# A transformer layer on eight cores: projection weights summed in the first stage, exponents between P copies, normed tiles transposed one step later

**Profile.** The page is one execution under the profiler, slowest core; times in us unless marked ns, Lnnn a source line. Parts: engine busy times, 40 slices in busy tenths (PEclk is TensorE's granted clock), DMA queues, the critical chain, the costliest instruction groups (busy, mean ns, idle before and its releaser), DMA issues.

```text
span 2721.3 us, 33338 instructions; the slowest of 8 cores (2716.3 to 2721.3 us)
## 1 busy us (share of the span) xinstructions
PE 2631.2 (97%) x12448; PEld 1205.5 (44%) x12448; DVE 1391.8 (51%) x1675; ACT 668.3 (25%) x820; POOL 221.6 (8%) x420
## 2 busy tenths in 40 slices
PE   8999999688899999999999999999999999999996
PEld 3444444334444444444444444444444444444442
DVE  5634314645677778787777777777740111100112
ACT  4223112335433323233333333332310000100001
POOL 0000000000011111111111111111100000000000
PEclk9999999889999999999999999999999999999998
DMA  8744410333244444444444444444435322652221
GB/s 259 224 118 113 113 50 36 125 120 150 100 149 135 148 136 149 141 145 143 142 147 137 154 134 151 133 141 148 157 128 178 109 93 76 218 178 78 78 78 70
DMA packets 106976, 359.31 MB, mean 132 GB/s; under 512 B 12608, under 2 KB 12864, under 8 KB 98496
## 3 DMA queue, kind: packets, MB, share of 16 engines
q0 software_dynamic: 53760, 209.74, 24.3%
q1 hardware_dynamic: 52192, 147.08, 16.8%
q10 hardware_dynamic: 864, 0.35, 0.1%
HBM read 301.03 MB, written 56.10 MB: 131 GB/s over the span
## 4 chain that ended last, share of the span: by engine, by line
PE 92%; DVE 2%; DVEq 2%; ACT 2%; issue 1%; DMA 0%; ACTq 0%; SPq 0%
PE PSA L969 12%; PE PSA L970 12%; PE PSB L970 12%; PE PSB L969 12%; PE PSA L1008 6%; PE PSA L1007 6%; PE PSB L1007 6%; PE PSB L1008 6%; PE PSA L801 2%; PE PSA L803 2%; PE PSA L802 2%; PE PSB L812 2%; PE PSB L813 2%; PE PSB L811 2%; DVEq L720 2%
## 5 line engine op out<-in xcount | busy, mean ns | idle before, releaser
L392 ACT ACTIVATE QM<-QW 128x1024 f32<-128x1024 f32 x288 | 304.7, 1058 | 633.1 <-DVE WG L572 289.4
L570 DVE SCALAR_TENSOR_TENSOR QW<-QM,QW 128x1024 f32<-128x1024 f32 x288 | 352.9, 1225 | 22.9 <-issue 1.3
L969 PE MATMUL PSA<-XT,WG 128*128 128x512 bf16 x768 | 293.3, 382 | 6.4 <-DVE R L719 3.8
L970 PE MATMUL PSA<-XT,WG 128*128 128x512 bf16 x768 | 293.2, 382 | 0.0
L969 PE MATMUL PSA<-XT,WU 128*128 128x512 bf16 x768 | 291.1, 379 | 0.0
L970 PE MATMUL PSA<-XT,WU 128*128 128x512 bf16 x768 | 291.1, 379 | 0.0
L969 PE MATMUL PSB<-XT,WG 128*128 128x512 bf16 x768 | 291.1, 379 | 0.0
L970 PE MATMUL PSB<-XT,WG 128*128 128x512 bf16 x768 | 291.1, 379 | 0.0
L969 PE MATMUL PSB<-XT,WU 128*128 128x512 bf16 x768 | 291.1, 379 | 0.0
L970 PE MATMUL PSB<-XT,WU 128*128 128x512 bf16 x768 | 291.1, 379 | 0.0
L1007 PE MATMUL PSA<-WD,F 128*128 128x512 bf16 x720 | 272.9, 379 | 0.0
(11 more groups left out here) (161 smaller groups left out, 3363.3 us busy)
## 6 DMA issues: line engine op xcount, KB each, us to landing
QW<-wgate POOLq DMA_DIRECT2D x96, 512.0 KB, 3.9
QW<-wup POOLq DMA_DIRECT2D x96, 512.0 KB, 4.8
QW<-wdown POOLq DMA_DIRECT2D x96, 512.0 KB, 4.0
WD<-sc_d SPq DMA_DIRECT2D x96, 512.0 KB, 3.3
sc_d<-DO POOLq DMA_DIRECT2D x96, 256.0 KB, 2.7
XF<-x_seq_t SPq DMA_DIRECT2D x64, 256.0 KB, 5.3
PRJ<-proj POOLq DMA_DIRECT2D x16, 1024.0 KB, 7.5
sc_f<-FO SPq DMA_DIRECT2D x54, 256.0 KB, 2.0
```

Source lines behind the costliest of these rows:

```text
L392: e.activation(QM[j % 2][:], QW[j % 4][:], AF.Copy, bias=0.0, scale=SHIFT).then_inc(s_qv, 1)
L570: e.scalar_tensor_tensor(w[:], m[:], MAGIC_MIN, w[:], MAXOP, SUB)
L969: e.matmul(b[h], w, XT[h][:, :, 0, d, :], start=d == 0, stop=False)
L970: mm = e.matmul(b[h], w, XT[h][:, :, 1, d, :], start=False, stop=d == DC - 1)
```

**Starting point.**

| what | value |
|---|---|
| time, median of 3 (lowest) | 2722.86 us (2722.62 us) |
| the profiled execution: its time, its span | 2722.83 us, 2721.3 us |
| TensorE busy | 2631.2 us, 97% of the span |
| VectorE, ScalarE busy | 1391.8 us (51%), 668.3 us (25%) |
| stretch 60 to 400 us (stage 1): TensorE, VectorE busy | 340.00 of 340 us, 140.78 us |
| stretch 520 to 570 us (attention): TensorE, VectorE busy, clock | 28.46 of 50 us, 31.77 us, 0.80 |
| stretch 620 to 670 us (projection): the same | 42.72 of 50 us, 31.61 us, 0.93 |
| TensorE waits for the Z copy before a P transpose (L866) | 27.5 us in 6 waits |
| for the low normed tile (L943) | 11.5 us in 7 |
| for the P copy before values (L880) | 10.5 us in 5 |
| for the last added tile before gate (L969) | 3.8 us in 1 |
| for XT copies before gate (L969) | 2.7 us in 1 |

**Task.**

```python
# B, T, D = 4, 2048, 2048; 16 heads' width in Q, 4 groups in K and V; I = 6144
Q = x @ WQ.T + bQ
K = (x @ WK.T + bK)                 # 512 wide, tiled 4 times to 2048
V = (x @ WV.T + bV)                 # 512 wide, tiled 4 times to 2048
scores = einsum('btd,bsd->bts', Q, K)          # one softmax over all of D, causal
attn = softmax(where(causal, -inf, scores)) / sqrt(128)
x = layernorm(x + (attn @ V) @ proj)
wq = w.astype(float8_e4m3fn).astype(float32)   # for each weight of the FFN
x = layernorm(x + ((silu(x @ gate_q * gs) * (x @ up_q * us)) @ down_q) * ds)
```

**Modification.** Sums and splits of proj move from attention to stage 1 (steps 65 to 91). Their halves go through DRAM (`sc_p`) and come back as `PS`. The eight early rounding pieces move from stage 1 to attention, two in each of q = 3 to 6. In attention the exponents of the tile two ahead alternate with the copies of P from the third on. In the projection, tile t's first quarter is followed by the transposes of normed tile t - 2, where tile t - 1 was transposed after all of tile t; tile 6 is transposed between the first gate and up matmuls.

```diff
@@ -71,8 +71,8 @@
 WQ_AT = {12 + (5 * w) // 4: w for w in range(DC)}
-RND_A1 = {66: 1, 67: 1, 70: 1, 71: 1, 74: 1, 75: 1, 78: 1, 79: 1}
-assert sum(RND_A1.values()) == NP_EARLY
+PROJ_AT = {65 + (7 * j) // 4: (j // 4, j % 4) for j in range(16)}
+assert len(PROJ_AT) == 16 and max(PROJ_AT) < NX
@@ -80,7 +80,8 @@
 SCOL = [0, 512, 1024] + [0] * (NQ - 3)
-PROJ_AT = [0, 0, 2, 3, 3, 4, 4, 0]
+RND_AT = [0, 0, 0, 2, 2, 2, 2, 0]
+assert sum(RND_AT) == NP_EARLY
 SCORE_AT = [3, None, 4, 5, 6, 7, None, None]
@@ -152,8 +154,11 @@
     XF = [at(f"XF{i}", 198 + 2 * i, [128, 512], F32) for i in range(XFN)]
-    PSH = at("PSH", 122, [128, 4 * D], BF16)
-    PSL = at("PSL", 138, [128, 4 * D], BF16)
+    PRJ = [at(f"PRJ{i}", 2 + 8 * i, [128, D], F32) for i in range(3)]
+    ACC = at("ACC", 26, [128, D], F32)
+    PSO = at("PSO", 34, [128, 2 * D], BF16)
+
+    PS = [at(f"PS{i}", 122 + 8 * i, [128, 2 * D], BF16) for i in range(4)]
     P32 = [at("P32a", 154, [128, T], F32), at("P32b", 162, [128, T], F32)]
     PHh = at("PHh", 170, [128, T], BF16)
@@ -162,8 +167,6 @@
     PT = [at(f"PT{i}", 182 + 2 * i, [128, 1024], BF16) for i in range(3)]
     MSK = [at(f"MSK{i}", 188 + i, [128, 512], BF16) for i in range(2)]
-    ACC = at("ACC", 190, [128, D], F32)
-    PRJ = [at(f"PRJ{i}", (2, 10, 18, 198)[i], [128, D], F32) for i in range(4)]
     R = [at(f"R{i}", 154 + 8 * i, [128, D], F32) for i in range(2)]
@@ -282,10 +285,12 @@
             e.dma_start(out=MSK[i][:], in_=masks[i]).then_inc(s_msk, 16)
-        e.wait_ge(s_pa, 12)
-        e.dma_start(out=XO[1][:], in_=x_own[1]).then_inc(s_xo[1], 16)
-        e.wait_ge(s_psl, 4)
-        e.dma_start(out=XO[0][:], in_=x_own[0]).then_inc(s_xo[0], 16)
+        e.wait_ge(s_xd, NX)
+        e.wait_ge(s_po, 64)
+        for gg in range(4):
+            e.dma_start(out=PS[gg][:], in_=sc_p[gg]).then_inc(s_ps, 16)
+        for t in range(2):
+            e.dma_start(out=XO[t][:], in_=x_own[t]).then_inc(s_xo[t], 16)
         for t in range(NQ):
             if t + 2 < NQ:
@@ -352,26 +357,27 @@
             e.dma_start(out=QW[j % 4][:], in_=src[i][:, p * 1024:(p + 1) * 1024]).then_inc(s_qw[j % 4], 16)
+
         e.wait_ge(s_wqa, DC)
+
+        def proj_out(gg):
+            e.wait_ge(s_psl, gg + 1)
+            e.dma_start(out=sc_p[gg], in_=PSO[:]).then_inc(s_po, 16)
+
+        e.wait_ge(s_xl, 54)
+        for j in range(16):
+            gg, r = j // 4, j % 4
+            if j >= 3:
+                e.wait_ge(s_pa, proj_add[j - 3] + 1)
+            e.dma_start(out=PRJ[j % 3][:], in_=proj[(gg + 4 * r) * 128:(gg + 4 * r + 1) * 128, :]
+                        ).then_inc(s_pj[j % 3], 16)
+            if j >= 6 and r == 2:
+                proj_out(gg - 1)
+        proj_out(3)
+
         for j in range(4):
             load(j)
-        for j in range(NP_EARLY):
-            e.wait_ge(s_qd, j + 1)
-            if j + 4 < NP_EARLY:
-                load(j + 4)
-
-        for j in range(16):
-            gg, r = j // 4, j % 4
-            if j == 3:
-                e.wait_ge(s_xl, NX)
-            if j >= 4:
-                e.wait_ge(s_pa, proj_add[j - 4] + 1)
-            e.dma_start(out=PRJ[j % 4][:], in_=proj[(gg + 4 * r) * 128:(gg + 4 * r + 1) * 128, :]
-                        ).then_inc(s_pj[j % 4], 16)
-        e.wait_ge(s_pa, 12)
-        for j in range(NP_EARLY, NP_EARLY + 4):
-            load(j)
-        for j in range(NP_EARLY, NPC):
+        for j in range(NPC):
             k, i, p = PIECES[j]
             e.wait_ge(s_qd, j + 1)
@@ -428,22 +434,24 @@
                 e.wait_ge(s_const, 96)
                 evict_hi(*EVICT_AFTER[n])
-            if n == 64:
-                shift(1, NP_EARLY)
-            if n in RND_A1:
-                shift(1, NP_EARLY)
+            if n - 1 in PROJ_AT and PROJ_AT[n - 1][1] == 2:
+                gg = PROJ_AT[n - 1][0]
+                e.wait_ge(s_pa, 3 * gg + 3)
+                if gg:
+                    e.wait_ge(s_po, 16 * gg)
+                e.activation(PSO[:, 0:D], ACC[:], AF.Copy).then_inc(s_psh, 1)
         evict_hi(*EVICT_END)
-        def expo(q):
-            e.wait_ge(s_mx, q + 1)
-            if q >= 2:
-                e.wait_ge(s_ph, G0[q - 1])
-                e.wait_ge(s_rr, q - 1)
-            for g in range(NG[q]):
-                w = GW[q][g]
-                o = SCOL[q] + g * 512
-                e.activation(P32[q % 2][:, g * 512:g * 512 + w], PSA[:, o:o + w], AF.Exp, bias=NEGM[q % 2][:],
-                             scale=1.0, accum_out=RS[q % 2][:, g:g + 1]).then_inc(s_ex, 1)
+        def expo(q, g):
+            if g == 0:
+                e.wait_ge(s_mx, q + 1)
+                if q >= 2:
+                    e.wait_ge(s_ph, G0[q - 1])
+                    e.wait_ge(s_rr, q - 1)
+            w = GW[q][g]
+            o = SCOL[q] + g * 512
+            e.activation(P32[q % 2][:, g * 512:g * 512 + w], PSA[:, o:o + w], AF.Exp, bias=NEGM[q % 2][:],
+                         scale=1.0, accum_out=RS[q % 2][:, g:g + 1]).then_inc(s_ex, 1)
         def pt_copy(q, g):
@@ -457,20 +465,22 @@
             e.activation(QZ[:, q * 1024:(q + 1) * 1024], TB[j % 2][:], AF.Copy).then_inc(s_ev, 1)
-        for q in range(3):
-            expo(q)
+        expo(0, 0)
+        expo(1, 0)
+        expo(2, 0)
+        expo(2, 1)
+        e.wait_ge(s_po, 64)
+        shift(1, NPC)
         for q in range(NQ):
             pt_copy(q, 0)
             if NG[q] > 1:
                 pt_copy(q, 1)
-            if SCORE_AT[q]:
-                expo(SCORE_AT[q])
-            for g in range(2, NG[q]):
-                pt_copy(q, g)
-            for gg, k in proj_items[sum(PROJ_AT[:q]):sum(PROJ_AT[:q + 1])]:
-                if k == 2:
-                    e.wait_ge(s_pa, 3 * gg + 3)
-                    e.activation(PSH[:, gg * D:(gg + 1) * D], ACC[:], AF.Copy).then_inc(s_psh, 1)
+            for g in range(4):
+                if SCORE_AT[q] and g < NG[SCORE_AT[q]]:
+                    expo(SCORE_AT[q], g)
+                if g + 2 < NG[q]:
+                    pt_copy(q, g + 2)
+            shift(RND_AT[q], NPC)
             if q:
                 zt_copy(q - 1)
@@ -491,15 +501,15 @@
         for t in range(NQ):
-            if t:
-                xt_copy(t - 1, 0)
-                xt_copy(t - 1, 1)
+            if t >= 2:
+                for k in range(4):
+                    xt_copy(t - 2, k)
             e.wait_ge(s_var, t + 1)
             e.activation(SD[:, t % 2:t % 2 + 1], VE[:, t % 2:t % 2 + 1], AF.Sqrt).then_inc(s_sd, 1)
-            if t:
-                xt_copy(t - 1, 2)
-                xt_copy(t - 1, 3)
             norm(t)
+        for t in (6, 7):
+            for k in range(4):
+                xt_copy(t, k)
         def silu(k):
@@ -520,10 +530,6 @@
             e.activation(f_slot(i, h)[:, 0:512], FF[h][:], AF.Copy).then_inc(s_fh, 1)
-        e.wait_ge(s_pa, 12)
-        shift(1, NPC)
-        for k in range(4):
-            xt_copy(7, k)
         for i in range(IC + 1):
             if i:
@@ -592,6 +598,22 @@
             e.tensor_tensor(WQL[:, w * 512:(w + 1) * 512], WQR[w % 2][:], WQH[:, w * 512:(w + 1) * 512], SUB
                             ).then_inc(s_wql, 1)
+
+        def proj_step(gg, k):
+            blocks = [PRJ[(4 * gg + r) % 3] for r in range(4)]
+            for r in ((0, 1), (2,), (3,), ())[k]:
+                j = 4 * gg + r
+                e.wait_ge(s_pj[j % 3], 16 * (j // 3 + 1))
+            if k == 0:
+                if gg:
+                    e.wait_ge(s_psh, gg)
+                e.tensor_tensor(ACC[:], blocks[0][:], blocks[1][:], ADD).then_inc(s_pa, 1)
+            elif k < 3:
+                e.tensor_tensor(ACC[:], ACC[:], blocks[k + 1][:], ADD).then_inc(s_pa, 1)
+            else:
+                e.wait_ge(s_psh, gg + 1)
+                e.tensor_tensor(PSO[:, D:2 * D], ACC[:], PSO[:, 0:D], SUB).then_inc(s_psl, 1)
+            e.drain()
         for n in range(NX):
@@ -623,8 +645,8 @@
             if n in EVICT_AFTER:
                 evict_lo(*EVICT_AFTER[n])
-            if n in RND_A1:
-                rnd(1)
+            if n in PROJ_AT:
+                proj_step(*PROJ_AT[n])
         evict_lo(*EVICT_END)
@@ -648,22 +670,6 @@
             e.drain()
             e.tensor_single_scalar(RR[q % 2][:], RR[q % 2][:], INV_SQRT_HS, MUL).then_inc(s_rr, 1)
-            e.drain()
-
-        def proj_step(gg, k):
-            if k == 0:
-                for r in range(2):
-                    e.wait_ge(s_pj[r], 16 * (gg + 1))
-                if gg:
-                    e.wait_ge(s_psh, gg)
-                e.tensor_tensor(ACC[:], PRJ[0][:], PRJ[1][:], ADD).then_inc(s_pa, 1)
-            elif k < 3:
-                e.wait_ge(s_pj[k + 1], 16 * (gg + 1))
-                e.tensor_tensor(ACC[:], ACC[:], PRJ[k + 1][:], ADD).then_inc(s_pa, 1)
-            else:
-                e.wait_ge(s_psh, gg + 1)
-                sl = slice(gg * D, (gg + 1) * D)
```

(31 more changed lines are left out.)

**Estimate beforehand.** Where the change acts, VectorE's queue, with ScalarE behind it, was taken as the limit, not TensorE. 2722.9 - 13 (attention) - 1 (exponents) + 1 (projection) gave about 2710 us, 8 in 10 between 2700 and 2720.

**After the run.** The kernel needs nearly the same time, 0.39% less.

| | before | after |
|---|---|---|
| median of all six runs | 2722.78 us | 2714.12 us |
| the profiled execution: its time, its span | 2722.83, 2721.3 us | 2709.85, 2708.3 us |

The ratio of the times is 0.9961, with a 95% interval of 0.9946 to 0.9975: about 10.6 us (2722.8 x 0.0039) are saved, 6.8 to 14.7 by the interval. In the last two of these a pair of cores or a whole die was granted a clock of 0.980 to 0.982, where all cores of the first two had 0.988 or 0.989; that is why the ratio gives less than the 13.0 us between the two profiled executions.

What follows compares the result with a forecast made beforehand.

Steps and rivals of the forecast that it cites:

- 13 us saved in attention: Attention: shorter waits at q = 4, 5 and 6, with q = 3 equal, gain about 13 us.
- 1 by earlier P copies: Attention: exponents interleaved with P copies shorten waits mostly beside the chain, 1 us more at best.
- 1 lost in the projection: Output projection and on to gate: turning one step later saves perhaps 0.1 us a tile, tile 6 costs about 2; net 1 lost.
- q = 5 and 6: Attention, sixth and seventh query tiles: bursts of 11.9 us become two roundings of 6.6, gaining 5.3 us in each.
- A rounding: Attention, q = 3 to 6: one bit operation and two passes, 3.14 us, about 3.3 with drains, 6.6 a tile.
- At q = 4: Attention: ScalarE waits for one rounding and shifts for 1.1 us, not two sums and a 1.9 us copy; saves about 2.3.
- vanish by name only: Output projection: the 11.5 us low-half wait becomes a wait for freed banks; the VectorE and ScalarE loop repeats every 14.57 us.
- transposing tile 6 later: After the first gate matmuls: these transposes, no longer inside an idle stretch, cost about 2 us.
- The slower way: Stage 1 and before gate: delayed x tiles eat the gain and a longer idle stretch lowers the clock, giving 2727 us.
- The feared stall in stage 1: Stage 1: 1 MB projection loads let go at step 54 delay the x tiles, and TensorE stalls 15 us.
- The idle stretch before gate: Before gate: part of the slower case, a longer idle stretch lowers the clock; no separate size given.

**Why the prediction was right.**

**The cause.** The forecast was 2710 us: 13 us saved in attention, 1 by earlier P copies, 1 lost in the projection. The ratio of 0.9961 on 2722.8 us is a saving of 10.6 us, to a median of 2711.4, and the two profiled executions differ by 13.0. The main cause is that in attention's sixth and seventh query tiles (q = 5 and 6) 5.5 us less stand in VectorE's queue between the split of P (the attention weights) and the scaling of Z (the product with the values). Four operations on proj, with a 1.9 us copy of ScalarE between them, had taken 11.9 us there; two roundings take 6.4. In stage 1, where proj is summed now, TensorE stayed busy throughout. With this move alone, both new orders taken back, the kernel took 2709.97 to 2710.21 us, the whole gain; with both orders alone and no move it was slower by 0.16%.

**The terms of attention.** A rounding was priced at 3.3 us with drains; two took 6.4, so q = 5 and 6 gave 5.5 us each where 5.3 were forecast. At q = 4, 2.3 us were forecast because ScalarE copies out the transposed Z only after its share of VectorE's burst: this copy starts at 507.09 instead of 509.37 us, 2.3 us. Small gains of 0.2 and 0.8 us between the bursts, whose cause stays open, make up the 14.3 us at the first P copy of the last tile. That the bursts count was shown from the other side too. With all four roundings of q = 5 and 6 replaced by plain copies of 0.69 us, that P copy came another 7.5 us earlier and the profiled execution took 2701.3 us, 8.5 less than the changed kernel's 2709.85.

**The exponents.** It was said that the earlier P copies lie beside the chain and bring 1 us at best. With the exponents in one block again, TensorE waited 10.2 us for P copies in place of 8.3, and the kernel took 2710.3 to 2710.5 us: nothing that can be measured.

**The projection.** It was said that TensorE's 11.5 us wait for the low bf16 half of the normed tile would vanish by name only, because a loop of VectorE and ScalarE sets the pace, and that transposing tile 6 later costs 2 us. The wait became one of 10.6 us for PSUM banks, the period from norm pass to norm pass went from 14.71 to 14.63 us, and the way from the first gate matmul to the last copies of transposed tiles grew by 2.1 us. With the old order put back the 11.2 us wait returned and the kernel took 2708.8 to 2710.7 us. When two of the loop's four statistics passes were left out, the period fell to 13.33 us and the kernel to 2700.0 to 2700.8, some 9 us: the loop is the limit.

One term was missed. From the first P copy of the last tile to the first norm pass it took 31.8 us in place of 30.4. Some 0.8 us of it is TensorE's clock: its matmuls stood 0.43 us apart for about 5 us, where it was about 3 before, and the transposes of Z behind them started 15.0 us after the P copy in place of 14.3, and 12.6 in the run with plain copies, which had no matmul at 0.43 there. The other 0.6 is the new order of the projection, for with the old one it took 31.2 us.

**What was luck.** From the first P copy of the last tile to the last copies of transposed tiles the changed kernel lost 3.1 us (14.3 - 11.2), where 1 was forecast. Behind these copies it gained 1.8 us that nobody forecast (13.0 - 11.2), because the kernel before ran its next matmuls at the low clock for a while and the changed one did not. This goes with the new order of the projection. In the 40 us around and behind the copies 16 of the 24 cores of the three profiled kernels with the old order were granted a clock of 0.96 to 0.98; of the 40 cores of the five with the new order, 39 were granted 1.00 and one 0.98. So the new order costs some 2 us ahead of the copies and gets most of it back behind them, which is why taking it back changed nothing; why the clock behaves so stays open. The forecast had the cost alone, and that the total fits all the same is luck.

**The slower way.** The feared stall in stage 1, where 1 MB loads of proj meet the x tiles, did not come: TensorE was busy in 240.00 of 240 us from 60 to 300 and in 130.00 of 130 from 300 to 430, before and after, though on core 3 DMA moved 180 GB/s instead of 148 and then 124 instead of 67. The idle stretch before gate did grow, from 3.8 to 6.5 us, and the low clock behind it lasted 4.8 us instead of 4.0, which costs some 0.4 us.

**What to carry to other kernels.**

A long wait of the busiest engine is not the gain of removing it. Ask what releases the wait, and what the next one would be: here TensorE's 11.5 us turned into 10.6 under another name, while leaving two VectorE passes of 0.69 us out of each turn of the loop that set the pace gave about 9 us over seven periods. An engine that is 51% busy over the span can still be the limit of a stage by what stands ahead of one urgent operation in its queue; move that work to a stage where the engine's time is free, or at least (which no run here tried by itself) spread it over the tiles whose other work covers it.

**What the runs showed of the hardware that was not expected.**

TensorE can pay for a wait twice. After the 6.5 us wait ahead of gate the chain of the changed kernel shows its matmuls at 0.43 us each, and at 0.22 only from 691.36 us on, 4.8 us after they began:

```profile
690.60 0.43 PE PSA L976
691.02 0.34 PE PSA L975
691.36 0.22 PE PSA L976
```

These are the two levels of its clock, 1.2 and 2.4 GHz. The Trainium skill, TensorE: Matmul & The Clock Gate, section "Wait — 56ns, not 53.3ns?", states a spacing of 426.7 and 215.7 ns for 512 columns; the trace agrees with 0.43 and 0.22 us. Not every wait is followed by it, and where it falls differs between cores and kernels; it can be as large as a term of the forecast. The last wait for XT copies, the copies of transposed normed tiles, is 2.7 us in both kernels. Behind it the kernel before ran at 0.43 us for a while on its slowest core, the changed one did not. That is most of the 10 matmuls that the first row (before) lacks beside the second (after), and the 1.8 us that the changed kernel gains between these copies and the end.

```profile
720.00:760.00 40.00, 39.70 (x177) 0.96 0.45 143
```

```profile
720.00:760.00 40.00, 40.00 (x187) 1.00 0.46 145
```

VectorE's passes over 1024 columns of 32-bit values cost 0.69 us with one source (the bit operation and the plain copy) and 1.23 with two. The Trainium skill, VectorE: DVE Perf Modes, section "Mode 2×_2P — use both read ports for one tensor", says that a single-source operation in SBUF gets twice the rate even for fp32 and a two-source one does not. By that rule the plain copy would have been priced at the bit operation's 0.69 us; the trace agrees.
